# Rows broadcast by TensorE instead of through DRAM, one matmul for each mean, and another order of the attention scores, in a fused two-layer tower

## The chip, the cores and the metric

The kernel runs on one core of one Trainium2 chip. The metric is the time of one execution on the device, in microseconds (us); lower is better. The time before is 4073.68 us, the median of three runs (4072.44 to 4075.14).

## The reference

Everything is float32. The input is 32 sequences of 64 tokens; the width is 1024. After a filter stage that makes `h`, the tower runs two layers:

```python
h = tok(x)                                           # complex exponential filters
h = h + attention(layernorm(h))                      # 16 heads of 64, rotary, causal, softmax
h = h + nf4_linear(layernorm(h)) + bias              # 1024 x 1024, weights dequantized from 4 bits
h = h + mamba(layernorm(h))                          # below
h = h + lora_experts(layernorm(h))                   # 1024 x 1024 base, 8 experts of rank 16, top 2

# mamba: D = 2048 channels, N = 16 states, R = 64
u, gate = split(x @ W_in.T)                          # 1024 -> 2 x 2048
u = silu(causal_conv4(u) + conv_b)
dt, Bm, Cm = split(u @ Wx.T, [64, 80])               # 64 + 16 + 16 values for each token
dt, Bm, Cm = (rmsnorm(a) * w for a in (dt, Bm, Cm))
delta = softplus(dt @ Wdt.T + dt_bias)
state_t = exp(delta_t * A) * state_{t-1} + (delta_t * u_t) * B_t
y_t = sum over n of state_t[:, n] * C_t[n]           # needs C_t on every channel's partition
out = ((y + u * D) * silu(gate)) @ W_out.T
```

## The kernel before

The 32 sequences are worked off in 4 blocks of 8, so that a block has T = 512 tokens. Data lies with channels on the 128 partitions and tokens along the free axis. A product with a weight matrix goes by strips of 128 output channels: SyncE loads a strip's 1024 x 128 weights into `raw`, ScalarE (ACT) rounds them to float32r (`wh`, L642), GpSimd (POOL) makes the rest `wl` (L522), and TensorE (PE) adds up 24 matmuls of 128x128 weights on 512 columns in a bank of `psg` (L947): `wh` with `xh`, `wl` with `xh`, `wh` with `xl`, for 8 chunks each. A block has 98 strips. Loads and splits run up to three strips ahead of PE. Each engine works through one list of instructions in program order, and semaphores join them.

The stages of a block, with the start on PE in block 0 of the profile: attention (about 230 us; the q, k and v strips of head pair `j`, then `logits(j)`, `values(j)`, `turned` and `weighted`), the 4-bit linear (450), W_in with the convolution (502), the gate strips (593), the scan over 16 x 4 groups of states (703), W_out (1041), the last linear with the experts (1130). What the change touches:

- **The layer norms.** For norms 1, 2 and 3 of a block VectorE (DVE) keeps a running sum `hs` (the tile `xs` under another name) of the chunks of `h` as they are updated: `add_to_sum`, for chunks 0 to 6 (L1592). PE's `norm(b, L)` takes the mean by two float32 matmuls with a constant matrix: on `hs` (L1043), and, once the last chunk is updated, on chunk 7 (L1045). DVE then centres (L1547), ACT rounds (L650), and PE goes on with the next two strips together (`strip_pair`, L985, L991), in which each matmul waits for its chunk.
- **The scores.** `logits(j)` makes 16 matmuls, 8 sequences by 2 heads: 64x64 weights on 64 columns in float32 (L1098). Head `e` reads partitions 64e to 64e + 63 and writes the same partitions of bank 2 + e of `psx`. The loop over the sequences is the outer one, so the heads alternate.
- **The gate strips** `m` = 0 to 15. PE makes strip m; DVE multiplies by `rstd` (L1771); ACT takes silu (L819) and stores the result in DRAM (L822). In between, PE makes the 96 rows of dt, B and C (`prm_sums`, L1246), they are normalised, and `xs[0:96]` is ready in step 3 (`s_xs`). In step 5 PE transposes it for B (`b_columns`, L1258) and DVE makes `dgB` (L1763). In step 7 `delta(0)` runs on PE (L1173) and `soft(0)` on ACT.
- **C on all partitions.** In step 4 ACT's queue stores the 16 rows of C in DRAM (`c_store`, L804, 4 issues), and in steps 6, 8, 9 and 11 it reads each group of 4 rows back to all 128 partitions (`c_spread`, L812, 1 MB each): into `cb_lo` and `cb_hi`. POOL waits for them (`s_cb`) ahead of its first product with C (L561).
- **The W_out strips.** DVE's part is written out: 8 times an update of `h` (L1796) and, for m < 7, an `add_to_sum`.

Of the kernel before, what the change touches and what calls it, by code (L numbers as in the profile page):

```python
# [176 lines left out]
def tower(nc, ins, out, nblk=NBLK, stop=9):  # L177
    with ExitStack() as ctx:
# [9 lines left out]
        c_rows = nc.dram_tensor("c_rows", [NBLK, NQ, 1, NB * 4 * S], F32, kind="Internal").ap()  # L188
# [87 lines left out]
        with ExitStack() as c:  # L276
            cb_hi = sb("cb_hi", [P, 2, NB, 4, S], F32, c)
# [54 lines left out]
        s_z = sem("s_z")  # L332
        s_crow, s_cb = sem("s_crow"), sem("s_cb")
# [7 lines left out]
        s_dA, s_w, s_scan, s_p, s_acc, s_y = sem("s_dA"), sem("s_w"), sem("s_scan"), sem("s_p"), sem("s_acc"), sem("s_y")  # L341
        s_dgD = sem("s_dgD")
# [56 lines left out]
        def _(sp):  # L399
# [49 lines left out]
            for b in range(nblk):  # L449
# [11 lines left out]
                if stop >= 4:  # L461
# [13 lines left out]
                    for q in range(2):  # L475
                        sp.wait_ge(s_gst[q], b * (16 * (DC // 2)) + 16 * (DC // 2) + 16)
                    settle(sp)
# [37 lines left out]
        def _(pool):  # L515
# [19 lines left out]
            for b in range(nblk):  # L535
# [5 lines left out]
                if stop >= 4:  # L541
                    split_loop(b, WIN0, 8)
                    splits(b, WOUT0, WOUT0 + AHEAD)
                    for q in range(2):
                        pool.wait_ge(s_gst[q], b * (16 * (DC // 2)) + 16 * (DC // 2) + 16)
                    pool.wait_ge(s_cb, 16 * NQ * (b + 1))
# [25 lines left out]
        def _(act):  # L572
# [93 lines left out]
            for b in range(nblk):  # L666
# [51 lines left out]
                if stop >= 4:  # L718
# [81 lines left out]
                    def c_store():  # L800

                        act.wait_ge(s_xs, b + 1)
                        for k in range(NQ):
                            act.dma_start(c_rows[b, k, 0].rearrange("(b n s) -> n b s", b=NB, n=4),  # L804
                                          xs[RDT + NST + 4 * k:RDT + NST + 4 * k + 4, :].rearrange("p (b s) -> p b s", b=NB)
                                          ).then_inc(s_crow, 16)

                    def c_spread(k):

                        act.wait_ge(s_crow, 16 * NQ * (b + 1))  # L810
                        act.wait_ge(s_hst, 16 * b + 16)
                        act.dma_start((cb_lo, cb_hi)[k // 2][:, k % 2, :, :, :].rearrange("p b n s -> p (b n s)"),  # L812
                                      c_rows[b, k].to_broadcast([P, NB * 4 * S])).then_inc(s_cb, 16)

                    for m in range(DC):
# [6 lines left out]
                        act.dma_start(gates[b, m], gt[:, m % 2, :]).then_inc(s_gst[m % 2], 16)  # L822
                        if m == 1:
# [4 lines left out]
                        if m == 4:  # L828
                            c_store()
                        if m in (6, 8, 9, 11):  # L830
# [1070 lines left out]
```

## Time and profile before

| | |
|---|---|
| median of 3 runs | 4073.68 us (4072.44 to 4075.14) |
| the profiled execution | 4075.14 us, of which the span from first to last instruction is 4073.3 |
| PE, matmuls | 3868.0 us busy, 95% of the span |
| DVE | 2674.6 us, 66% |
| POOL | 2235.6 us, 55% |
| ACT | 2057.9 us, 51% |
| granted TensorE clock | mean 0.983 of full |
| DMA | 320.18 MB, mean 79 GB/s |

The first 230 us are the filter stage; then each block takes some 955 us. "Busy" of PE counts from a matmul's start to its modelled end, and consecutive matmuls overlap, so the distance from one start to the next tells more than the mean duration. One float32 matmul appears as two records, a float32r matmul as one.

### The profile page before, as it was taken

How to read it: one execution, taken by the hardware profiler on the slowest of the kernel's cores; microseconds unless marked ns; L12 is line 12 of the kernel's file. 1: busy time of each engine (PE TensorE's matmuls, PEld its weight loads, DVE VectorE, ACT ScalarE, POOL GpSimd, SP SyncE). 2: the span in 40 equal slices, each digit the busy share in tenths (PEclk: the TensorE clock that was granted, in tenths of full speed). 3: DMA queues.
4: the chain of work that ended last, by engine and by line, in shares of the span. 5: the costliest groups of instructions: out<-in, count | busy, mean ns of one | idle time of the engine just before them, and what ended most of it. 6: DMA issues, size and time to landing. Idle time of an engine off the chain costs nothing.

```text
span 4073.3 us, 59277 instructions
## 1 busy us (share of the span) xinstructions
PE 3868.0 (95%) x22816; PEld 2542.0 (62%) x22816; DVE 2674.6 (66%) x2922; ACT 2057.9 (51%) x3012; POOL 2235.6 (55%) x972
## 2 busy tenths in 40 slices
PE   4899999999999999999999999999999999999998
PEld 1568777444678777544577877644377877744466
DVE  6965562999356563799635565499835557299943
ACT  7842344777232343777433233577633234477732
POOL 0023343999533343799733434599943443389952
PEclk7999999999999999999999999999999999999999
DMA  4242234000322224200132223400132223400022
GB/s 113 78 145 83 83 113 158 10 16 15 116 99 84 73 92 153 71 16 16 66 108 99 83 68 122 143 13 16 40 109 99 78 88 104 157 29 16 15 85 73
DMA packets 96697, 320.18 MB, mean 79 GB/s; under 512 B 12353, under 2 KB 16705, under 8 KB 91841
## 3 DMA queue, kind: packets, MB, share of 16 engines
q1 hardware_dynamic: 80320, 275.70, 20.6%
q10 hardware_dynamic: 16128, 41.03, 3.0%
q8 instruction: 173, 2.83, 0.3%
q14 instruction: 76, 0.61, 0.1%
HBM read 272.51 MB, written 44.17 MB: 78 GB/s over the span
## 4 chain that ended last, share of the span: by engine, by line
PE 35%; issue 32%; DVE 20%; POOL 11%; ACT 1%; POOLq 0%; ACTq 0%; DVEq 0%
PE psg L947 20%; DVE sb_wst L1746 17%; POOL sb_wl L522 9%; PE psx L1198 4%; PE psg L1017 3%; POOL sb_wst L561 2%; PE psg L1214 2%; PE psg L1022 1%; PE psx L1246 1%; DVE psg L1719 1%; DVE psg L1718 1%; PE psg L1317 1%; PE psx L964 0%; PE psg L1173 0%; DVE sb_rt L1834 0%
## 5 line engine op out<-in xcount | busy, mean ns | idle before, releaser
L522 POOL TENSOR_TENSOR sb_wl<-sb_raw,sb_wh 128x1024 fp32r<-128x1024 f32 x388 | 959.1, 2476 | 1760.0 <-ACT sb_wh L642 1759.7
L1746 DVE TENSOR_TENSOR_SCAN sb_wst<-sb_dA,psx 128x1024 f32<-128x1024 f32 x512 | 1130.2, 2268 | 9.4 <-PE psx L1198 7.4
L642 ACT ACTIVATE sb_wh<-sb_raw 128x1024 fp32r<-128x1024 f32 x388 | 407.5, 1053 | 558.7 <-PE psg L947 227.6
L784 ACT ACTIVATE sb_dA<-sb_dlt,sb_a_sb 128x504 f32<-128x504 f32 x1024 | 647.0, 705 | 51.8 <-DVE sb_wst L1746 49.6
L1198 PEld LDWEIGHTS psx<-sb_dgB,sb_duT 64*128 64x128 f32 x4096 | 360.4, 188 | 462.5 <-DVE sb_wst L1746 323.4
L1198 PE MATMUL psx<-sb_dgB,sb_duT 64*128 64x256 f32 x4096 | 587.4, 406 | 51.0 <-DVE sb_wst L1746 49.4
L1214 PE MATMUL psg<-sb_wst,sb_cst 64*64 64x512 f32 x4096 | 611.6, 623 | 17.3 <-POOL sb_wst L561 16.4
L561 POOL TENSOR_TENSOR sb_wst<-sb_wst,sb_cb_hi 128x1024 f32<-128x1024 f32 x256 | 596.1, 2362 | 29.9 <-DVE sb_wst L1746 29.5
L561 POOL TENSOR_TENSOR sb_wst<-sb_wst,sb_cb_lo 128x1024 f32<-128x1024 f32 x256 | 600.7, 2371 | 10.6 <-DVE sb_wst L1746 10.2
L947 PE MATMUL psg<-sb_xh,sb_wh 128*128 128x512 f32 x2080 | 532.1, 398 | 12.6 <-POOL sb_wl L522 7.1
L947 PE MATMUL psg<-sb_xh,sb_wl 128*128 128x512 f32 x2080 | 515.6, 390 | 0.0
L947 PE MATMUL psg<-sb_xl,sb_wh 128*128 128x512 f32 x2080 | 514.0, 389 | 0.0
L947 PEld LDWEIGHTS psg<-sb_xh,sb_wh 128*128 128x128 f32 x2080 | 382.6, 188 | 107.1 <-issue 15.3
L947 PEld LDWEIGHTS psg<-sb_xh,sb_wl 128*128 128x128 f32 x2080 | 390.3, 188 | 82.5
L947 PEld LDWEIGHTS psg<-sb_xl,sb_wh 128*128 128x128 f32 x2080 | 390.6, 188 | 81.1
L1214 PEld LDWEIGHTS psg<-sb_wst,sb_cst 64*64 64x64 f32 x4096 | 125.1, 133 | 208.6 <-issue 208.4
L1771 DVE TENSOR_TENSOR psg<-psg,sb_rstd 128x512 f32<-128x512 f32 x64 | 44.8, 700 | 316.0 <-PE psg L947 316.0
L1796 DVE TENSOR_TENSOR sb_h<-sb_h,psg 128x512 f32<-128x512 f32 x32 | 22.0, 688 | 257.3 <-PE psg L947 135.5
L1708 DVE SCALAR_TENSOR_TENSOR sb_cv<-psg,sb_conv,sb_cv 128x504 f32<-128x504 f32 (+2 forms) x192 | 141.0, 735 | 27.8 <-DVE sb_cv L1706 4.1
L775 ACT ACTIVATE sb_twin<-psg 128x512 f32<-128x512 f32 x128 | 69.5, 595 | 172.1 <-PE psg L1222 172.1
L693 ACT ACTIVATE sb_ah<-sb_ao 128x512 fp32r<-128x512 f32 x32 | 20.2, 632 | 193.3 <-DVE sb_ao L1664 193.3
L650 ACT ACTIVATE sb_xh<-sb_xc 128x512 fp32r<-128x512 f32 x128 | 79.1, 618 | 76.5 <-DVE sb_xc L1547 66.6
(274 smaller groups left out, 4959.8 us busy)
## 6 DMA issues: line engine op xcount, KB each, us to landing
sb_raw<-in_w SPq DMA_DIRECT2D x360, 512.0 KB, 3.5
sb_raw<-w_ffn_dequantized SPq DMA_DIRECT2D x32, 512.0 KB, 3.3
gates<-sb_gt ACTq DMA_DIRECT2D x64, 256.0 KB, 2.2
sb_gin<-gates SPq DMA_DIRECT2D x64, 256.0 KB, 2.7
h_after_tok<-sb_h SPq DMA_DIRECT2D x4, 2048.0 KB, 8.9
sb_cb_lo<-c_rows ACTq DMA_DIRECT2D x8, 1024.0 KB, 6.3
sb_cb_hi<-c_rows ACTq DMA_DIRECT2D x8, 1024.0 KB, 7.4
sb_h<-h_after_tok SPq DMA_DIRECT2D x4, 2048.0 KB, 7.7
```

What stands on the lines that cost most here:

```text
L522: pool.tensor_tensor(rest(b, i0), raw[:, i0 % RAW, :, :], high(b, i0).bitcast(F32), ALU.subtract).then_inc(s_wl, 1)
L561: pool.tensor_tensor(x, x, cb, ALU.mult).then_inc(s_p, 1)
L642: A(high(b, i0), raw[:, i0 % RAW, :, :], ACT.Copy).then_inc(s_wh, 1)
L650: A(xh[:, k, :], xc[:, k, :], ACT.Copy).then_inc(s_xh, 1)
L775: ins_ = A(twin[:, r, :], psg[:, r, :], ACT.Copy)
L784: ins_ = A(dA[:, (m * NQ + k) % RING, :, n, 1:S], dlt[:, m % 2, :].rearrange("p (b s) -> p b s", b=NB)[:, :, 1:S], ACT.Exp, scale=a_sb[:, ...
L947: ins_ = mm(psg[:, bank, :], w_[:, s_, k, :], x_[:, k0 + k, :], start=start and n == 0, stop=stop_ and n == 3 * KC - 1)
L1017: mm(psg[:, bank, :], w_[:, slot(b, i0 + s), k, :], X[:, k + KC * s, :], start=(k == 0 and n == 0 and s == 0), stop=False)
L1198: ins_ = mm(psx[:, 2 * j + r, :].rearrange("p (a t e) -> p a t e", a=8, e=2)[:, :, :, e], duT[r0:r0 + 64, m % 2, i * P:(i + 1) * P], dgB[r ...
L1214: ins_ = mm(psg[64 * c:64 * c + 64, r, :], C("fold")[r0:r0 + 64, :], wst[r0:r0 + 64, (m * NQ + k) % RING, :, 2 * half + c, :], start=(k == ...
L1708: ins_ = stt(y[:, :, d:S], x[:, :, 0:S - d], tap(3 - d), y[:, :, d:S], ALU.mult, ALU.add)
L1746: v.tensor_tensor_scan(wst[:, x, 4 * j:4 * j + 4, :, :].rearrange("p b n s -> p (b n s)"), dA[:, x, 4 * j:4 * j + 4, :, :].rearrange("p b ...
```

## The change

1. `c_store`, `c_spread` and the DRAM tensor go. In step 0 ACT writes a matrix `pick` of 16 selecting weights (96 x 16 x 128, one activation, float32r). In step 4 ACT rounds `xs[0:96]` to `xsh` and DVE makes the rest `xsl`. After the strips of steps 5 to 8, PE's `c_rows(k)` makes four rows of C each: for each row two float32r matmuls, `pick[n]` with `xsh` and with `xsl`, 96x128 on 512 columns, into one of the four banks of `psx`. ACT copies the even ones to `cb_lo` or `cb_hi`, DVE the odd ones (128x512 each). A bank is used again when it has been copied. PE's `b_columns` waits for `xsl` instead of `xs`. PE, SyncE and POOL wait for all copies ahead of the scan stage, DVE for all of `c_rows` ahead of the memset in step 9.
2. `norm(b, L)`: `add_to_sum` also takes chunk 7, and PE makes one float32 matmul on `hs` after it, in place of two.
3. `logits(j)`: the loop over the heads becomes the outer one.
4. DVE's part of the W_out strips becomes a hardware loop of 4 turns by 2 strips, with chunk numbers and semaphore values from a register.

```diff
-                    def c_store():
-                        act.wait_ge(s_xs, b + 1)
-                        for k in range(NQ):
-                            act.dma_start(c_rows[b, k, 0].rearrange("(b n s) -> n b s", b=NB, n=4),
-                                          xs[RDT + NST + 4 * k:RDT + NST + 4 * k + 4, :].rearrange("p (b s) -> p b s", b=NB)
-                                          ).then_inc(s_crow, 16)
-                    def c_spread(k):
-                        act.wait_ge(s_crow, 16 * NQ * (b + 1))
-                        act.wait_ge(s_hst, 16 * b + 16)
-                        act.dma_start((cb_lo, cb_hi)[k // 2][:, k % 2, :, :, :].rearrange("p b n s -> p (b n s)"),
-                                      c_rows[b, k].to_broadcast([P, NB * 4 * S])).then_inc(s_cb, 16)
+                    def prm_high():
+                        act.wait_ge(s_xs, b + 1)
+                        A(xsh[0:PRM, :], xs[0:PRM, :], ACT.Copy).then_inc(s_xsh, 1)
+                    def spread_even(k):
+                        act.wait_ge(s_hst, 16 * b + 16)
+                        for n in (4 * k, 4 * k + 2):
+                            act.wait_ge(s_bcm, b * NST + n + 1)
+                            A((cb_lo, cb_hi)[n // 8][:, n // 4 % 2, :, n % 4, :],
+                              psx[:, n % 4, :].rearrange("p (b s) -> p b s", b=NB), ACT.Copy).then_inc(s_bc[0], 1)
...
+                        if m == 0:
+                            A(pick[0:PRM, :, :], C("ident", RDT + NST, NST)[0:PRM, :].unsqueeze(2).to_broadcast([PRM, NST, P]),
+                              ACT.Copy).then_inc(s_pick, 1)
...
-                            c_store()
-                        if m in (6, 8, 9, 11):
-                            c_spread((6, 8, 9, 11).index(m))
+                            prm_high()
+                        if 5 <= m <= 8:
+                            spread_even(m - 5)
...
             def norm(b, L):
-                pe.wait_ge(s_hs, (3 * b + L) * KC)
-                mm(psx[:, 0, :], C("mean"), hs[:, :], start=True, stop=False)
-                pe.wait_ge(s_upd, b * UPDS + L * 8 + CR_UPD)
-                mm(psx[:, 0, :], C("mean"), h[:, KC - 1, :], start=False, stop=True).then_inc(s_mean, 1)
+                pe.wait_ge(s_hs, (3 * b + L) * (KC + 1))
+                mm(psx[:, 0, :], C("mean"), hs[:, :], start=True, stop=True).then_inc(s_mean, 1)
...
-                        for bb in range(NB):
-                            for e in range(2):
+                        for e in range(2):
+                            for bb in range(NB):
                                 r0 = 64 * e
...
-                        pe.wait_ge(s_xs, b + 1)
+                        pe.wait_ge(s_xsl, b + 1)
...
+                    def c_rows(k):
+                        if k == 0:
+                            pe.wait_ge(s_pick, b + 1)
+                        for n in range(4 * k, 4 * k + 4):
+                            if n >= 4:
+                                pe.wait_ge(s_bc[n % 2], b * (NST // 2) + (n - 4) // 2 + 1)
+                            mm(psx[:, n % 4, :], pick[0:PRM, n, :], xsh[0:PRM, :], start=True, stop=False)
+                            mm(psx[:, n % 4, :], pick[0:PRM, n, :], xsl[0:PRM, :], start=False, stop=True).then_inc(s_bcm, 1)
...
+                        if 5 <= m <= 8:
+                            c_rows(m - 5)
...
+                    for q in range(2):
+                        pe.wait_ge(s_bc[q], b * (NST // 2) + NST // 2)
                     drives(0, 0)
...
-                        if L is not None and m < KC - 1:
+                        if L is not None:
                             add_to_sum(b, L, m)
...
+                    def prm_low():
+                        v.wait_ge(s_xsh, b + 1)
+                        tt(xsl[0:PRM, :], xs[0:PRM, :], xsh[0:PRM, :].bitcast(F32), ALU.subtract).then_inc(s_xsl, 1)
...
+                    def spread_odd(k):
+                        v.wait_ge(s_hst, 16 * b + 16)
+                        for n in (4 * k + 1, 4 * k + 3):
+                            v.wait_ge(s_bcm, b * NST + n + 1)
+                            v.tensor_copy((cb_lo, cb_hi)[n // 8][:, n // 4 % 2, :, n % 4, :],
+                                          psx[:, n % 4, :].rearrange("p (b s) -> p b s", b=NB)).then_inc(s_bc[1], 1)
...
+                        if m == 4:
+                            prm_low()
+                        if 5 <= m <= 8:
+                            spread_odd(m - 5)
                         if m == 5:
                             diagonals()
                         if m == 9:
+                            v.wait_ge(s_bcm, b * NST + NST)
...
-                    for m in range(KC):
-                        v.wait_ge(s_strip, strip_done(b, m * 2 + 1 + WOUT0))
-                        tt(hk(m), hk(m), psg[:, m % 2, :], ALU.add).then_inc(s_upd, 1)
-                        if m < KC - 1:
+                    with loop(v, 4) as jj:
+                        for q in range(2):
+                            m = jj * 2 + q
+                            v.wait_ge(s_strip, strip_done(b, m * 2 + 1 + WOUT0))
+                            tt(hk(m), hk(m), psg[:, q, :], ALU.add).then_inc(s_upd, 1)
                             add_to_sum(b, 3, m)
```

## Rows read from the trace of the kernel before

**Rows 1.** The page: busy us, share of the span and instructions of each engine.

```profile
PE 3868.0 (95%) x22816; PEld 2542.0 (62%) x22816; DVE 2674.6 (66%) x2922; ACT 2057.9 (51%) x3012; POOL 2235.6 (55%) x972
```

**Rows 2.** Gate stage, blocks 0, 3: length, busy PE PEld DVE ACT POOL; PEclk; DMA.

```profile
628.00:703.00 75.00, 75.00 (x331) 59.98 (x329) 20.17 (x31) 39.68 (x50) 28.70 (x12) 1.00 0.55 193
...
3495.00:3569.00 74.00, 74.00 (x328) 59.67 (x327) 19.58 (x31) 39.46 (x49) 28.70 (x12) 1.00 0.56 195
```

**Rows 3.** A stretch of the attention stage, block 0; columns as above.

```profile
270.00:400.00 130.00, 130.00 (x976) 105.83 (x976) 77.48 (x145) 36.55 (x49) 51.46 (x20) 1.00 0.26 86
```

**Rows 4.** Gate stage in order of time, PE: start, us, line, what.

```profile
645.10 0.60 PE L1258 MATMUL psg<-sb_cst,sb_xs 96*128 96x96 f32 x4
...
649.24 1.98 PE L947 MATMUL psg<-sb_xl,sb_wh 128*128 128x512 f32 x8
651.05 1.98 PE L947 MATMUL psg<-sb_xh,sb_wh 128*128 128x512 f32 x8
```

**Rows 5.** Gate stage, ACT and DVE: groups from 640 to 700 us.

```profile
L819 ACT ACTIVATE sb_gt<-psg 128x512 f32<-128x512 f32 x11 | 6.6, 598 | 20.7 <-DVE psg L1771 20.7
...
L1771 DVE TENSOR_TENSOR psg<-psg,sb_rstd 128x512 f32<-128x512 f32 x11 | 7.7, 700 | 44.3 <-PE psg L947 44.3
```

**Rows 6.** POOL's first work for the scan stage; DMA issues of the gate stage.

```profile
708.46 0.15 POOL L548 MEMSET sb_dA<- 128x32 f32 x1 [1.72 <-DMA gates<-sb_gt]
...
sb_cb_lo<-c_rows ACTq DMA_DIRECT2D x2, 1024.0 KB, 5.8
```

**Rows 7.** Attention in order of time, PE: the scores, the transposes behind them.

```profile
304.00 1.15 PE L1098 MATMUL psx<-sb_kc,sb_qc 64*64 64x64 f32 x32
...
305.07 0.66 PE L1107 MATMUL psg<-sb_cst,sb_vT 128*128 128x128 f32 x4
...
305.49 2.09 PE L947 MATMUL psg<-sb_xh,sb_wh 128*128 128x512 f32 x8
```

**Rows 8.** PE groups of the kernel: shapes, count, busy us, mean ns.

```profile
L1098 PE MATMUL psx<-sb_kc,sb_qc 64*64 64x64 f32 x1024 | 36.7, 221 | 0.0
```

**Rows 9.** Small matmuls on the whole array, and PE behind them, in order of time.

```profile
1154.76 0.95 PE L1348 MATMUL psx<-sb_cst,sb_tA 128*128 128x8 f32 x8
1155.56 0.96 PE L947 MATMUL psg<-sb_xh,sb_wh 128*128 128x512 f32 x3
```

**Rows 10.** Norm 1 of block 0, in order of time.

```profile
449.04 1.02 PE L1043 MATMUL psx<-sb_xs,sb_cst 128*128 128x512 f32 x2
449.24 0.69 DVE L1608 TENSOR_TENSOR sb_h<-sb_hT,psg 128x512 f32<-128x512 f32 x1 [4.03 <-PE psg L947]
...
449.98 1.13 PE L1045 MATMUL psx<-sb_h,sb_cst 128*128 128x512 f32 x2
```

**Rows 11.** Norm 2 of block 0, in order of time, to PE's variance matmul.

```profile
500.95 0.75 DVE L1611 SCALAR_TENSOR_TENSOR sb_h<-psg,sb_bias,sb_h 128x512 f32<-128x512 f32 x1
...
501.75 1.13 PE L1045 MATMUL psx<-sb_h,sb_cst 128*128 128x512 f32 x2 [0.72 <-DVE sb_h L1611]
...
516.50 1.02 PE L976 MATMUL psx<-sb_tA,sb_cst 128*128 128x512 f32 x2
```

**Rows 12.** The same two PE steps in block 1, in order of time.

```profile
1457.60 1.12 PE L1045 MATMUL psx<-sb_h,sb_cst 128*128 128x512 f32 x2 [0.72 <-DVE sb_h L1611]
...
1471.37 1.02 PE L976 MATMUL psx<-sb_tA,sb_cst 128*128 128x512 f32 x2
```

**Rows 13.** Stretches behind norm 2, blocks 0, 1 and 2; columns as in rows 2.

```profile
504.00:507.00 3.00, 2.52 (x6) 2.07 (x7) 3.00 (x6) 3.00 (x7) 0.00 (x0) 0.50 0.00 0
1460.00:1463.00 3.00, 2.67 (x11) 1.93 (x12) 3.00 (x6) 3.00 (x7) 0.00 (x0) 1.00 0.02 5
2416.00:2419.00 3.00, 3.00 (x8) 2.38 (x9) 3.00 (x6) 3.00 (x7) 0.00 (x0) 0.54 0.00 0
```

**Rows 14.** Two of the 84 `add_to_sum` on DVE, in order of time.

```profile
439.08 0.69 DVE L1592 TENSOR_TENSOR sb_xs<-sb_xs,sb_h 128x512 f32<-128x512 f32 x1
...
496.29 2.56 DVE L1592 TENSOR_TENSOR sb_xs<-sb_xs,sb_h 128x512 f32<-128x512 f32 x1
```

More of the change, by code:

```diff
@@ L187, in tower @@
         gates = nc.dram_tensor("gates", [NBLK, DC, P, T], F32, kind="Internal").ap()
-        c_rows = nc.dram_tensor("c_rows", [NBLK, NQ, 1, NB * 4 * S], F32, kind="Internal").ap()
         cst = sb("cst", [P, NCONST])
@@ L276, in tower @@
         with ExitStack() as c:
+            sb("over_a", [P, 2 * KC, T], F32, c)
+            xsh = sb("xsh", [P, T], F32R, c)
+            xsl = sb("xsl", [P, T], F32R, c)
+            pick = sb("pick", [P, NST, P], F32R, c)
+        with ExitStack() as c:
             cb_hi = sb("cb_hi", [P, 2, NB, 4, S], F32, c)
@@ L331, in tower @@
         s_prm, s_prms, s_prmA, s_xs = sem("s_prm"), sem("s_prms"), sem("s_prmA"), sem("s_xs")
-        s_z = sem("s_z")
-        s_crow, s_cb = sem("s_crow"), sem("s_cb")
+        s_pick, s_bcm, s_z = sem("s_pick"), sem("s_bcm"), sem("s_z")
+        s_bc = [sem("s_bc_even"), sem("s_bc_odd")]
         s_bt, s_dgB = sem("s_bt"), sem("s_dgB")
@@ L341, in tower @@
         s_dA, s_w, s_scan, s_p, s_acc, s_y = sem("s_dA"), sem("s_w"), sem("s_scan"), sem("s_p"), sem("s_acc"), sem("s_y")
+        s_xsh, s_xsl = sem("s_xsh"), sem("s_xsl")
         s_dgD = sem("s_dgD")
@@ L476, in _ @@
                         sp.wait_ge(s_gst[q], b * (16 * (DC // 2)) + 16 * (DC // 2) + 16)
+                        sp.wait_ge(s_bc[q], b * (NST // 2) + NST // 2)
                     settle(sp)
@@ L544, in _ @@
                     for q in range(2):
+                        pool.wait_ge(s_bc[q], b * (NST // 2) + NST // 2)
                         pool.wait_ge(s_gst[q], b * (16 * (DC // 2)) + 16 * (DC // 2) + 16)
-                    pool.wait_ge(s_cb, 16 * NQ * (b + 1))
                     settle(pool)
@@ L1590, in add_to_sum @@
                 v.wait_ge(s_upd, b * UPDS + (L - 1) * 8 + m + 1 + CR_UPD)
-                v.wait_ge(s_hs, (3 * b + L - 1) * KC + m + 1)
+                v.wait_ge(s_hs, (3 * b + L - 1) * (KC + 1) + m + 1)
                 tt(hs[:, :], hs[:, :], hk(m), ALU.add).then_inc(s_hs, 1)
```

## The prediction

> **What bounds the kernel now.** I read the page first. PE has matmuls in flight for 95% of the span, no other engine has two thirds [rows 1]. That is an average, so I read next, by stretches of time, the two stages in which the change gives PE work. In the gate stage PE is busy for the whole of each stretch, at full clock, in all four blocks, while DVE, ACT and POOL are busy for a quarter to a half [rows 2]. In the attention stage it is the same in all four: 130.00 of 130 us [rows 3]. The reader is to see that what PE gets more of there is paid in full, and that what leaves the DMA queues or ACT there gives nothing back: no load and no split makes PE wait. Last I read in order of time the places where PE does wait, the norms. The executions are alike from block to block, so a cost found in one block counts four times.
>
> **C by TensorE.** Per block PE gets 16 rows x 2 = 32 float32r matmuls of 512 columns. The strips give the price: eight of them start between 649.24 and 651.05, when the next strip begins, 0.226 us each [rows 4]. 32 x 0.226 = 7.2 us per block, **29 us** in all. Weights of 96 rows in place of 128 change nothing in the 512 columns that are streamed; as bounds I take 27 and 32 us. ACT gets the rounding (0.6 us), eight copies and `pick`. A copy out of PSUM costs what silu does, 0.60 us, and DVE's what its multiplication does, 0.70 [rows 5]. `pick` is 2048 elements for each partition, four times 0.60, about 2.4 us at most. For each strip of steps 5 to 8 that makes 1.2 us on ACT and 1.4 on DVE. What covers them is idle time: ACT waits 20.7 us for 11 silus, 1.9 for each, and DVE 44.3 us for 11 multiplications, 4.0 each [rows 5]. In step 5 DVE also makes `dgB` behind the copies, and its next multiplication may be some 0.3 us late; PE needs that bank only a strip later. Weights are split three strips ahead. So copies and splits stay hidden; were the cover gone, PE would wait for a bank for at most about one copy and one split, 2 us for each of `c_rows(1)` to `(3)`.
>
> What is removed was hidden as well. PE never waited for it [rows 2], and the 1 MB read-backs, 5.8 us from issue to landing, end long before POOL starts on the scan; POOL's last wait there, 1.72 us, is for the last gate store, not for C [rows 6]. Value: nothing. If something of that 1.72 us were owed to the traffic, it would be 4 x 1.7 = 7 us at the very most.
>
> **The scores.** 16 float32 matmuls, 32 records, stand between 304.00 and 305.07 [rows 7]. The last record lasts 0.22 us [rows 8], so the other starts are spread over 1.15 - 0.22 = 0.93 us. Is that two matmuls side by side? A float32 matmul of 512 columns on the whole array keeps PE from 449.04 to about 449.9, some 0.86 us [rows 10]: 0.107 us for 64 columns, and 16 of these in a row would stream for 1.71 us. They take 0.93, so pairs run together, and the pair is head 0 and head 1, which lie on different rows and columns of the array. With the heads outermost, eight matmuls in a row use one and the same quarter. Each quarter now turns over one record every 0.93 / 16 = 0.058 us; 32 of them one after another take 1.86 us. The cost is 0.93 us for each `logits`, with 4 blocks x 8 = 32 of them **30 us**. Lower bound: pure streaming, 1.71 - 0.93 = 0.78, or against the whole 1.07 us 0.64: 20 us in all. Upper bound: the next weights can't be loaded while the quarter still streams. On the whole array eight records with only 8 columns take 1155.56 - 1154.76 = 0.80 us, 0.10 each, and they are nearly nothing but weight loads [rows 9]; half the width is 0.05, added to the 0.053 of streaming 0.103 for each record, 3.3 us for the 32: 2.4 us more, 76 us in all. I take 0.93, since the transposes behind the scores are such a case: same rows and columns each time, as much to load as to stream, and four take 305.49 - 305.07 = 0.42, 0.105 each [rows 7]. That is the streaming alone; the loads are under it.
>
> The Trainium skill ("TensorE: Matmul & The Clock Gate", section "Part 3: Packing small matmuls — row/col tiling") says that a weight load overlaps matmuls in flight only where it goes to another row group. By that the new order would come near the upper bound, by the transposes of this trace it does not, and I go by the trace; the page's case stands among the rivals.
>
> **The norms.** In norm 1 the first matmul (449.04) runs beside the update of the last chunk (449.24 + 0.69 = 449.93), and the second starts at 449.98, as soon as that is done [rows 10]. In norm 2 the update ends at 501.70 and the matmul starts at 501.75, after 0.72 us in which PE had nothing [rows 11]. So the matmul that is taken away was free. What comes in its place, DVE's eighth addition, stands between update and matmul, and everything waits for the mean: centring, rounding, the next strips. It costs 0.69 us and a gap of some 0.03 [rows 14]. Twelve times (norms 1 to 3 in four blocks): 12 x 0.72 = **9 us**. An addition beside a POOL split takes up to 2.56 us [rows 14], but at the norms POOL has no split at that moment. The loop on DVE in W_out has the waits of the last turn in registers; I give it 0.1 to 0.3 us in each block, **1 us**. Elsewhere in that stage DVE waits for strips.
>
> **The clock.** In two of four blocks, behind norm 2, where PE had stood idle before and after the matmul on chunk 7, the granted clock was at its lower level, 1.2 GHz, for about 3 us (0.50 and 0.54), in block 1 at 2.4 GHz (1.00) [rows 13]. From that matmul to the variance it is 14.75 us with the lower level (501.75 to 516.50) and 13.77 without (1457.60 to 1471.37) [rows 11, 12]: 1.0 us. Now PE is idle longer at all twelve norms, as the first matmul is gone and the addition is waited for. I expect the lower level at about seven of twelve instead of two: **5 us**, between 0 and 10.
>
> **The sum.** 29 + 30 + 9 + 1 + 5 = 74 us on the profiled execution's own 4075.1 (a span of 4073.3 and 1.8 around it): 4149. That execution was 1.5 us above the median of the runs, 4073.7, so against the median the forecast is **4148 us**, 1.8% slower. The scan stage and the rest stay as they are. Bounds with the likeliest mechanism: 27 + 20 + 8 + 0 = 55 and 32 + 38 + 10 + 10 = 90, so 4129 to 4164, where 38 is the scores' cost if each switch also costs what it does in the strips, 0.226 less a quarter of the 0.86, 0.011 us for each record (32 x 32 x 0.011 = 11, of which I count 8, since some is in today's 0.058).
>
> **The rivals.**
> - *Weights not hidden in the scores.* As worked out, 76 in place of 30: 4194 us. For it: load and matmul on one quarter have never stood in a row in this kernel. Against it: transposes and strips. Chance 0.08.
> - *The scores cost nothing*, because the pairs' gain comes from loading, not from streaming, and loading under another matmul goes on in any order. Then 44 us remain: 4118. Against it: 0.93 us is less than the 1.71 of streaming on one quarter. Chance 0.05.
> - *`c_rows` waits for its banks* behind `soft(0)` or a split on ACT in steps 6 to 8: 2 us x 3 x 4 = 24 more, 4172. It decides as soon as ACT is more than the 1.9 us late that it idles before each silu. Chance 0.05.
> - *Not slower:* the read-backs are what keeps the weight loads and POOL's start late, and without them the scan stage starts earlier in each block. To balance 74 us it would have to give 18 us in each block; POOL's wait at that place is 1.72 us [rows 6], and the gate stage holds no idle time of PE at all [rows 2]. With that most of 7 us it would be 4141, slower all the same. It would need the added matmuls to cost under 2 us for each block. Chance 0.03.
> - *The clock does more harm*, with lower-level stretches within attention or gate stage: over 4164. Chance 0.04.
>
> **How the numbers follow.** The forecast's case has 0.75. The range holds it and the nearer parts of the case with waiting banks: 4128 to 4168. Left out are the scores for nothing (0.05), the weights not hidden (0.08) and part of the waiting banks and the clock, in all under 0.2. A change under 0.2% (8 us) can't be told from none here. All cases but one are slower by more: slower 0.96, same 0.02, faster 0.02.
>
> **What would show it.** In the changed kernel's gate stage PE should still have no gap, and be 7.2 us longer in each block, with 1.8 us between the strips of steps 5 to 8. The group of the scores should last 2.0 to 2.1 us instead of 1.15, with start after start 0.058 apart. At each norm one `add_to_sum` of 0.69 us should stand between the last update and PE's only mean matmul, with PE idle some 0.7 us longer. The scan stage should keep its length. The forecast is wrong if a record of the scores is closer to 0.03 or to 0.10 us, if PE waits for ACT or DVE between strips 5 and 9, or if the clock falls at other places than the norms.

## The result and the profile after

The changed kernel takes 4150.99 us (median of 4 runs, 4146.23 to 4151.47) against 4074.41 us for the kernel before (4 runs, 4072.44 to 4078.53): ratio 1.0188, 95% interval 1.0176 to 1.0201, 76.6 us slower. The forecast was 4148 in a range from 4128 to 4168. The profiled execution has a span of 4148.3 us, 75.0 more than that of before.

The page of the changed kernel, busy time and the DMA queue that ACT issues on (packets, MB, share of the engines' span), and that queue in the kernel before:

```profile
PE 3922.9 (95%) x22920; PEld 2601.4 (63%) x22920; DVE 2708.0 (65%) x2970; ACT 2082.5 (50%) x3052; POOL 2237.8 (54%) x972
...
q10 hardware_dynamic: 13248, 24.12, 1.8%
```

```profile
q10 hardware_dynamic: 16128, 41.03, 3.0%
```

PE is busy for 54.9 us more than in [rows 1], at the same share of a longer span. Some 17 MB of traffic have gone, and PE has gained nothing by it in the average.

**C by TensorE.** Changed kernel, PE in order of time behind strip 5 of block 0:

```profile
663.74 0.40 PE L1274 MATMUL psx<-sb_xsh,sb_pick 96*128 96x512 f32 x1
663.97 0.40 PE L1275 MATMUL psx<-sb_xsl,sb_pick 96*128 96x512 f32 x1
...
665.35 0.39 PE L1275 MATMUL psx<-sb_xsl,sb_pick 96*128 96x512 f32 x1
665.58 2.00 PE L954 MATMUL psg<-sb_xh,sb_wh 128*128 128x512 f32 x8
```

Eight matmuls take 665.58 - 663.74 = 1.84 us, 0.230 each, and the next strip follows at once. The gate stage of block 1, from the means of step 2 (L1257) to the first drive of the scan (L1203, the matmuls that feed the scan), its busy time as in [rows 2], and the same two instructions in the kernel before:

```profile
1611.65 1.02 PE L1257 MATMUL psx<-sb_sq,sb_cst 96*96 96x512 f32 x2
...
1694.23 2.00 PE L1203 MATMUL psx<-sb_dgB,sb_duT 64*128 64x256 f32 x16
```

```profile
1609.00:1691.00 82.00, 82.00 (x362) 65.84 (x361) 26.36 (x40) 40.95 (x55) 30.12 (x13) 1.00 0.34 116
```

```profile
1582.72 1.02 PE L1252 MATMUL psx<-sb_sq,sb_cst 96*96 96x512 f32 x2
...
1657.92 2.00 PE L1198 MATMUL psx<-sb_dgB,sb_duT 64*128 64x256 f32 x16
```

It lasts 82.58 us in every block, against 75.20 in every block before. That is 7.38 us for 32 matmuls, 29.5 in all, and PE has no gap between these two instructions in any block: no bank and no split was waited for.

**The scores.** Changed kernel, PE in order of time, to be held against [rows 7]:

```profile
306.86 1.90 PE L1103 MATMUL psx<-sb_kc,sb_qc 64*64 64x64 f32 x32
308.68 0.66 PE L1112 MATMUL psg<-sb_cst,sb_vT 128*128 128x128 f32 x4
```

A group lasts 1.90 instead of 1.15 us; from the first to the last start it is 1.68 instead of 0.93. From the first record of a block's first group to the last record of its last group it is 139.22 us in each block, 6.11 more than the 133.11 of before: 24.4 us in all.

How the 1.68 us come about can be read too. A view over a part of a group counts the records that overlap it. Within the first head, ten records take 0.74 us, the last of them 0.218:

```profile
307.02 0.74 PE L1103 MATMUL psx<-sb_kc,sb_qc 64*64 64x64 f32 x10
```

So one starts every (0.74 - 0.218) / 9 = 0.058 us, the rate of one quarter in the kernel before. And this many are in flight (the number in brackets behind PE's busy time) in 0.01 us of the first head, of the middle and of the second head, and in the kernel before:

```profile
307.35:307.36 0.01, 0.01 (x4) 0.01 (x2) 1.00 0.00 0
307.79:307.80 0.01, 0.01 (x7) 0.01 (x5) 1.00 0.00 0
308.25:308.26 0.01, 0.01 (x4) 0.01 (x3) 1.00 0.00 0
```

```profile
304.49:304.50 0.01, 0.01 (x8) 0.01 (x4) 1.00 0.00 0
```

In the middle both heads run at once. By the starts of single records the second head begins 0.754 us after the first one did; the first head then has three records to start, the last at 0.923. So the group takes 0.754 + 0.923 = 1.68 us from first to last start. With no overlap it would be 0.923 + 0.058 + 0.923 = 1.90 us.

**The norms.** Changed kernel, norm 1 and norm 3 of block 0 in order of time, to be held against [rows 10]:

```profile
456.70 0.69 DVE L1627 TENSOR_TENSOR sb_h<-sb_hT,psg 128x512 f32<-128x512 f32 x1 [4.03 <-PE psg L954]
457.42 0.69 DVE L1611 TENSOR_TENSOR sb_xs<-sb_xs,sb_h 128x512 f32<-128x512 f32 x1
...
458.17 1.13 PE L1050 MATMUL psx<-sb_xs,sb_cst 128*128 128x512 f32 x2 [1.50 <-DVE sb_xs L1611]
...
1146.86 0.69 DVE L1835 TENSOR_TENSOR sb_h<-sb_h,psg 128x512 f32 x1 [8.64 <-PE psg L954]
1147.67 0.69 DVE L1611 TENSOR_TENSOR sb_xs<-sb_xs,sb_h 128x512 f32<-128x512 f32 x1
...
1148.42 1.12 PE L1050 MATMUL psx<-sb_xs,sb_cst 128*128 128x512 f32 x2 [1.71 <-DVE sb_xs L1611]
```

From the start of the last update to the mean matmul it is 1.47 us in norm 1, against 0.74 before: 0.73 for the addition. In norm 3, behind the hardware loop, update and addition start 0.81 apart in place of 0.72. Together 9.1 us in twelve norms. In norm 1 PE now idles 1.50 us ahead of the matmul.

**The clock.** Changed kernel, stretches behind norm 1 (blocks 0, 1), norm 2 (block 0) and norm 3 (block 0); the columns are those of [rows 13], the number behind the last bracket is the granted clock:

```profile
461.00:464.00 3.00, 3.00 (x8) 2.37 (x9) 3.00 (x6) 3.00 (x7) 0.00 (x0) 0.55 0.00 0
1436.00:1439.00 3.00, 3.00 (x13) 1.95 (x13) 3.00 (x6) 3.00 (x7) 0.00 (x0) 1.00 0.01 3
513.00:516.00 3.00, 1.40 (x3) 0.62 (x3) 2.18 (x4) 1.47 (x3) 0.00 (x0) 0.50 0.00 0
1151.00:1154.00 3.00, 2.85 (x7) 2.30 (x8) 3.00 (x6) 3.00 (x7) 0.00 (x0) 0.50 0.54 175
```

Behind eight of the twelve norms the clock is at its lower level, 1.2 GHz: one norm 1, all four norms 2, three norms 3. From the mean matmul to the variance matmul of norm 2 in block 0:

```profile
511.63 2.08 PE L1050 MATMUL psx<-sb_xs,sb_cst 128*128 128x512 f32 x2 [2.31 <-DVE sb_xs L1611]
...
527.41 1.02 PE L983 MATMUL psx<-sb_tA,sb_cst 128*128 128x512 f32 x2
```

15.78 us, where it was 14.75 with the lower level and 13.77 without [rows 11, 12]. Some of these norms have the lower level for twice as long as norm 2 had it before. Summed over all twelve norms this way is 12.4 us longer than before.

So the 75.0 us of the two spans are: 29.5 for C, 24.4 for the scores, 9.1 for the additions, 12.4 for the clock behind the norms, 1.3 because the first group of scores starts later (271.44 instead of 270.12, ahead of anything that was changed), less 1.7 for the rest: the scan stage and the start of W_out, where the clock's lower stretches fall differently, are 3.6 shorter in sum, the other places 1.9 longer, most of it behind the last norm.

### The profile page after: what moved, and what is told of

Read it like the earlier page. It is cut to its first block, busy times and chain, and to the rows that moved or that the text cites. A ratio compares the mean times of both kernels' runs of the same rounds, so it can differ in the third digit from the quotient of the medians.

```text
span 4148.3 us, 59709 instructions
## 1 busy us (share of the span) xinstructions
PE 3922.9 (95%) x22920; PEld 2601.4 (63%) x22920; DVE 2708.0 (65%) x2970; ACT 2082.5 (50%) x3052; POOL 2237.8 (54%) x972
## 4 chain that ended last, share of the span: by engine, by line
PE 35%; issue 33%; DVE 20%; POOL 11%; ACT 1%; POOLq 0%; ACTq 0%; DVEq 0%
PE psg L954 20%; DVE sb_wst L1765 17%; POOL sb_wl L528 9%; PE psx L1203 4%; PE psg L1024 3%; POOL sb_wst L567 2%; PE psg L1219 2%; PE psg L1029 1%; PE psx L1251 1%; DVE psg L1738 1%; PE psg L1336 1%; DVE psg L1737 1%; PE psx L971 0%; PE psx L1274 0%; PE psx L1275 0%
## 5 line engine op out<-in xcount | busy, mean ns | idle before, releaser
L1203 PEld LDWEIGHTS psx<-sb_dgB,sb_duT 64*128 64x128 f32 x4096 | 359.5, 188 | 462.1 <-DVE sb_wst L1765 322.8
L1203 PE MATMUL psx<-sb_dgB,sb_duT 64*128 64x256 f32 x4096 | 587.1, 406 | 50.1 <-DVE sb_wst L1765 48.5
L1835 DVE TENSOR_TENSOR sb_h<-sb_h,psg 128x512 f32 x32 | 22.0, 687 | 260.6 <-PE psg L954 138.1
L1611 DVE TENSOR_TENSOR sb_xs<-sb_xs,sb_h 128x512 f32<-128x512 f32 x96 | 115.4, 1202 | 6.1
```

What stands on the lines that cost most here:

```text
L1203: ins_ = mm(psx[:, 2 * j + r, :].rearrange("p (a t e) -> p a t e", a=8, e=2)[:, :, :, e], duT[r0:r0 + 64, m % 2, i * P:(i + 1) * P], dgB[r ...
L1611: tt(hs[:, :], hs[:, :], hk(m), ALU.add).then_inc(s_hs, 1)
```

## The experiments

### One part alone: the scores

```diff
-                        for bb in range(NB):
-                            for e in range(2):
+                        for e in range(2):
+                            for bb in range(NB):
```

> The kernel before with only the loop over the heads made the outer one in the scores. By the theory of pairs (two heads' matmuls run side by side on different quarters of the array, and in the new order they stream one after another) the group of the scores goes from 0.93 us between its first and last start to 1.68, as in the changed kernel, and the time rises by 32 x 0.76 = 24 us, ratio 1.0060. Rival (the scores' part of the loss comes from something else in the changed kernel, such as the lower clock): under 10 us, ratio under 1.0025. Rival (loads not hidden): 76 us, 1.019.

Measured: 4101.82 us, ratio 1.0068 (1.0054 to 1.0081), 27.3 us. The scores alone, PE in order of time:

```profile
303.38 1.90 PE L1098 MATMUL psx<-sb_kc,sb_qc 64*64 64x64 f32 x32
305.21 0.66 PE L1107 MATMUL psg<-sb_cst,sb_vT 128*128 128x128 f32 x4
```

The same 1.90 us as in the changed kernel. 24.4 us lie within the measured interval, 10 and 76 don't: both rivals fall. In the profile most of what is above 24.4 stands at norm 2, 2.9 us in all: it has the lower clock behind it in all four blocks here, in two of four before, though the norms are the same. The weight loads of one quarter do go on under its own matmuls: load and stream together take 0.058 us for each record, where streaming alone needs 0.053 (half of the 0.107 worked out for a matmul of 64 columns).

### One part alone: C by TensorE

The kernel is the changed one with norms, scores and W_out's updates as before.

```diff
+                        if 5 <= m <= 8:
+                            c_rows(m - 5)
```

> The kernel before with only the broadcast of C by TensorE in place of the way through DRAM. By the theory of PE's list (32 matmuls at 0.23 us in each block, nothing given back) the time rises by 4 x 7.4 = 29.5 us, ratio 1.0072, and the gate stage lasts 82.6 instead of 75.2 us. Rival (the removed DMA traffic gives something back in the scan or at its start): the scan stage is shorter than 323 us by 1 us or more and the rise is under 25 us.

Measured: 4101.85 us, ratio 1.0066 (1.0052 to 1.0079), 27.3 us. The gate stage lasts 82.58 us in every block. The scan's drives last 322.9 us in the mean of the blocks, 323.3 before: 0.3 us less for each, 1.4 in all, no more than they differ from block to block (322.99 to 323.49 before). From the last drive to the last update of W_out it is 2.1 us less in all; the kernel with the norms alone and PE kept busy (below) still has the traffic, and it is 1.5 us shorter in each of the two places. So what the removed traffic gives back can't be told from nothing, and PE's list is the price.

### Half the matmuls for C

```diff
-                            mm(psx[:, n % 4, :], pick[0:PRM, n, :], xsh[0:PRM, :], start=True, stop=False)
-                            mm(psx[:, n % 4, :], pick[0:PRM, n, :], xsl[0:PRM, :], start=False, stop=True).then_inc(s_bcm, 1)
+                            mm(psx[:, n % 4, :], pick[0:PRM, n, :], xsh[0:PRM, :], start=True, stop=True).then_inc(s_bcm, 1)
```

> The broadcast of C by TensorE alone, with one matmul for each row instead of two; the rest of C behind its rounding to float32r is left out, so C is less exact. By the price of PE's list half of the 29.5 us goes: ratio 1.0035, the gate stage lasts 78.9 us instead of 82.6. Rival (PE waits for the copies of a bank, so that fewer matmuls save less): 80 us or more, ratio above 1.005.

Measured: 4086.86 us, ratio 1.0030 (1.0018 to 1.0042), 12.5 us. Its gate stage in block 1, from the same two instructions:

```profile
1580.98 1.02 PE L1259 MATMUL psx<-sb_sq,sb_cst 96*96 96x512 f32 x2
...
1659.92 2.00 PE L1205 MATMUL psx<-sb_dgB,sb_duT 64*128 64x256 f32 x16
```

78.94 us: 3.74 above 75.20 for 16 matmuls, where 32 cost 7.38. The price goes with the number of matmuls, and copies play no part.

### The read-backs of C twice

```diff
                             c_spread((6, 8, 9, 11).index(m))
+                        if m in (10, 12, 13, 14):
+                            if m == 10:
+                                act.wait_ge(s_cb, 16 * (2 * NQ * b + 3))
+                            if m == 12:
+                                act.wait_ge(s_cb, 16 * (2 * NQ * b + 5))
+                            c_spread((10, 12, 13, 14).index(m))
```

> The kernel before with each read-back of C made twice in a block (the second time in steps 10, 12, 13 and 14), so that the suspected cost of the removed DMA traffic is doubled. If what the change removed was hidden: no difference, ratio 0.999 to 1.001. If the read-backs hold up weight loads or POOL's start on the scan: 4 us or more in each block, over 1.004.

Measured: 4080.95 us over 10 runs, ratio 1.0014 (1.0005 to 1.0023), about 6 us: between the two expectations. A wait of block 1 at the gate stage (us, times, longest), and the first drive and POOL's first work for the scan there, in order of time:

```profile
ACT L848 <- DMA sb_cb_hi<-c_rows: 4.1, 1, 4.1
```

```profile
1658.26 2.00 PE L1204 MATMUL psx<-sb_dgB,sb_duT 64*128 64x256 f32 x16
...
1665.17 0.15 POOL L548 MEMSET sb_dA<- 128x32 f32 x1 [1.82 <-DMA gates<-sb_gt]
```

In blocks 1 and 2 the gate stage is 1.6 us longer, since ACT's list now holds a wait for an earlier read-back, and PE waits for ACT. The scan stage is longer as well, in all four blocks, by 0.65 to 1.5 us and 4.2 in all: POOL starts on it 6.9 us behind the first drive here, 6.1 to 8.4 in the four blocks, where it was 5.4 before. So a second round isn't hidden, and it is in part my own wait that shows. Of the second place, whether the traffic or ACT's later list holds up the gate stores that POOL waits for isn't shown. A single round held up nothing there: in the kernel with C by TensorE alone, without any of this traffic, POOL starts 5.5 us behind the first drive, no earlier than before.

### One part alone: the norms

```diff
-                mm(psx[:, 0, :], C("mean"), hs[:, :], start=True, stop=False)
-                pe.wait_ge(s_upd, b * UPDS + L * 8 + CR_UPD)
-                mm(psx[:, 0, :], C("mean"), h[:, KC - 1, :], start=False, stop=True).then_inc(s_mean, 1)
+                mm(psx[:, 0, :], C("mean"), hs[:, :], start=True, stop=True).then_inc(s_mean, 1)
...
-                        if m < KC - 1:
-                            add_to_sum(b, 3, m)
+                        add_to_sum(b, 3, m)
```

> The kernel before with only the one matmul for each mean (DVE adds the last chunk too), W_out's updates still written out. By the theory of the addition alone it rises by 12 x 0.72 = 9 us, ratio 1.0021. By the theory that PE's longer idle time also lets the clock fall behind most norms it rises by 15 to 22 us, 1.0037 to 1.0054, and the granted clock shows its lower level behind at least seven of the twelve norms.

Measured: 4110.88 us, ratio 1.0085 (1.0072 to 1.0099), 36.3 us, more than either theory gave, and far more than this part costs within the whole change. Norm 1 of block 0, PE in order of time, and stretches behind norm 1, norm 2 and at the start of W_out:

```profile
445.80 1.13 PE L1043 MATMUL psx<-sb_xs,sb_cst 128*128 128x512 f32 x2 [1.50 <-DVE sb_xs L1590]
...
448.53 0.76 PE L985 MATMUL psg<-sb_xh,sb_wh 128*128 128x512 f32 x1 [1.60 <-ACT sb_xh L650]
...
449.09 0.63 PE L985 MATMUL psg<-sb_xh,sb_wl 128*128 128x512 f32 x1
```

```profile
448.00:454.00 6.00, 5.47 (x13) 4.34 (x14) 6.00 (x11) 6.00 (x12) 0.00 (x0) 0.50 0.01 3
503.00:509.00 6.00, 5.67 (x14) 4.53 (x15) 6.00 (x11) 6.00 (x13) 0.00 (x0) 0.51 0.00 0
...
1042.00:1048.00 6.00, 5.77 (x14) 4.59 (x15) 5.88 (x10) 6.00 (x13) 0.00 (x0) 0.50 0.05 19
```

A float32r matmul lasts 0.63 us here, 0.39 elsewhere. The lower level stands behind all twelve norms and at W_out's start in each block, for 6 us and more at norms 1 and 2 and at W_out, for some 3 at norm 3. From mean to variance, norms 1 and 2 take 16.0 to 16.3 us in all blocks instead of 13.8 and, in two of the eight, 14.8. From the last drive to the last update of W_out it is 8.1 us more than before in the four blocks together, though nothing but DVE's last addition was changed there.

### The same with PE kept busy

Three float32 matmuls are added at each norm; their results are not used.

```diff
+                for _ in range(2):
+                    mm(psx[:, 0, :], C("mean"), h[:, 0, :], start=True, stop=True)
                 pe.wait_ge(s_hs, (3 * b + L) * (KC + 1))
                 mm(psx[:, 0, :], C("mean"), hs[:, :], start=True, stop=True).then_inc(s_mean, 1)
+                mm(psx[:, 1, :], C("mean"), h[:, 0, :], start=True, stop=True)
```

> The kernel before with one matmul for each mean, W_out's updates written out, and the three unused matmuls at each norm. Without them this kernel took 36 us more than before, 27 us more than the added additions. By the clock theory those 27 us go with PE's idle time: 9 to 13 us above before, ratio 1.002 to 1.0035, and no lower level behind any norm. Rival (the 27 us are something else, such as the longer chain of DVE): 1.007 or more.

Measured: 4079.49 us over 11 runs, ratio 1.0014 (1.0005 to 1.0023), 5.1 us. Norm 1 of block 0, PE in order of time, the stretch behind it, and two at the start of W_out:

```profile
446.24 1.88 PE L1043 MATMUL psx<-sb_h,sb_cst 128*128 128x512 f32 x4
...
447.95 1.08 PE L1045 MATMUL psx<-sb_xs,sb_cst 128*128 128x512 f32 x2
...
448.87 1.02 PE L1046 MATMUL psx<-sb_h,sb_cst 128*128 128x512 f32 x2
...
450.63 0.47 PE L985 MATMUL psg<-sb_xh,sb_wh 128*128 128x512 f32 x1 [0.74 <-ACT sb_xh L650]
```

```profile
453.00:459.00 6.00, 6.00 (x30) 3.83 (x29) 5.83 (x10) 5.30 (x11) 0.00 (x0) 1.00 0.01 3
...
1037.00:1040.00 3.00, 2.85 (x7) 2.30 (x8) 2.96 (x5) 3.00 (x7) 0.00 (x0) 0.50 0.55 228
1041.00:1047.00 6.00, 6.00 (x28) 4.97 (x27) 5.94 (x11) 4.77 (x9) 1.15 (x1) 1.00 0.00 0
```

Three more matmuls make this kernel 31 us faster. The additions still stand on the path, only PE's idle time is shorter (0.74 in place of 1.60 us behind the mean), and the clock stays at 2.4 GHz behind all twelve norms. That is shown, then: of the 36 us some 31 were the clock, and it came back when PE was kept busy at the norms. Not all of it lay there. Of the 34.5 us between the two profiles some 24 are at the norms. Nearly 10 are at the start of W_out, where no matmul was added and PE idles for the same 1.54 us ahead of the first strip in both: in block 0 the lower level lasts some 6 us behind that without the three matmuls, some 3 with them. Why it does isn't shown.

### The changed kernel with PE kept busy

The same three matmuls, in the changed kernel.

> The changed kernel with three matmuls added at each norm whose results are not used: two float32 ones on chunk 0 ahead of PE's wait for the sum, one behind the mean. They end before PE is needed. By the theory that idle PE at the norms lets the clock fall, the lower level behind the norms goes, and the time falls by 8 to 14 us against the changed kernel, ratio to the kernel before 1.0155 to 1.017. Rival (the clock falls for another reason, or its fall costs nothing because the norms wait for ACT): no gain, 1.018 to 1.020.

Measured: 4135.59 us, ratio 1.0146 (1.0130 to 1.0161), 15 us below the changed kernel. Stretches behind norm 1 of block 0 and norm 3 of blocks 0 and 1:

```profile
460.00:463.00 3.00, 2.25 (x9) 1.35 (x8) 3.00 (x6) 2.62 (x5) 0.00 (x0) 1.00 0.00 0
1151.00:1154.00 3.00, 3.00 (x16) 1.80 (x18) 3.00 (x6) 3.00 (x7) 0.00 (x0) 1.00 0.31 126
2124.00:2127.00 3.00, 3.00 (x17) 1.55 (x17) 3.00 (x6) 3.00 (x6) 0.00 (x0) 1.00 0.00 0
```

The three matmuls win back about 15 us, somewhat more than I had expected of them. Some 2 of these the kernel before loses as well, at norm 2 (next experiment), so that the clock took about 13 us of the change's 76.6, in line with the 12.4 us summed at the norms.

### The kernel before with PE kept busy

```diff
                 mm(psx[:, 0, :], C("mean"), h[:, KC - 1, :], start=False, stop=True).then_inc(s_mean, 1)
+                mm(psx[:, 1, :], C("mean"), h[:, 0, :], start=True, stop=True)
```

> The kernel before with one float32 matmul behind each mean whose result is not used, to keep PE from idling ahead of the next strips. By the clock theory the lower level behind norm 2 goes in blocks 0 and 2, 2 us less, ratio 0.9995, at the limit of what can be measured; this is the only version here that could beat both. Rival: the added matmul delays the next strips by up to 0.3 us at each norm, ratio 1.001.

Measured: 4073.06 us over 11 runs, ratio 0.9996 (0.9987 to 1.0005). As expected by the clock theory, and not to be told from before. All norms 2 now take 13.76 us from mean to variance. Nothing that was run beats the kernel before by more than the measurement's uncertainty.

### DVE's loop in W_out

The norms alone, with the updates as a loop of 4 turns.

```diff
-                    for m in range(KC):
+                    with loop(v, 4) as jj:
+                        for q in range(2):
+                            m = jj * 2 + q
```

> As the one before, with W_out's updates on DVE as a hardware loop too. By the theory that the loop costs only register steps at its last turn: 4 x 0.1 = 0.4 us above the kernel without the loop, not to be told from none by the times; in the trace the last update of h and the addition behind it start 0.81 us apart instead of 0.72. Rival: the loop costs 1 us or more in each block by its branches (ratio 0.001 above).

Measured: 4117.82 us, ratio 1.0101 (1.0086 to 1.0117), 6.9 above the one without the loop, with intervals that overlap. The profiles settle it: their spans differ by 6.9 us too, and the first scores start at 272.01 and 265.21, 6.8 apart, ahead of any loop or norm. Behind that the stages agree; W_out's part with the loop is 91.8 us against 91.6. The loop costs 0.1 to 0.2 us in each block, and the filter stage ahead of the blocks differs by some microseconds from execution to execution.

### C and scores together

The changed kernel with norms and W_out's updates as before.

> The changed kernel with the norms and W_out's updates as before: broadcast by TensorE and the new order of the scores alone. If these two add up: 27 + 27 = 54 us, with the price of PE's list alone 24.4 + 29.5 = 54, ratio 1.013. What the norms cost within the whole change is then 4151 less this, about 22 us, although alone they cost 36. Rival (the parts disturb each other beyond the norms): outside 1.0115 to 1.0150.

Measured: 4127.66 us, ratio 1.0130 (1.0114 to 1.0145), 53.3 us: the two add up (29.5 + 24.4 = 53.9). That leaves 76.6 - 53.3 = 23.3 us for norms and loop within the whole change, against 36 to 43 alone. Why the clock is at its lower level behind all norms there and behind eight here no run tells apart. It isn't a matter only of how long PE idles, which is the same 1.50 and 1.60 us in both. Kernels whose norms are as before differ too: norm 2 has the lower level behind it in none of the four blocks with runs of two in the scores (below), in two in the kernel before, in all four with the new order of the scores.

### How far PE looks ahead in the scores

Runs of two matmuls of a head, and, in the same way, of four:

```diff
-                        for bb in range(NB):
-                            for e in range(2):
+                        for b2 in range(0, NB, 2):
+                            for e, bb in ((0, b2), (0, b2 + 1), (1, b2), (1, b2 + 1)):
```

> The kernel before with the heads changing after every second matmul of the scores instead of after every one. If matmuls start strictly in order and only the last record of one head runs beside the first of the other, a group of 32 records has 7 changes and takes about 25 steps of 0.054 us, 1.3 us from first to last start: 32 x 0.37 = 12 us more, ratio 1.003. If a longer look ahead lets the two heads run side by side in any order nearby: 0.93 us as now, ratio 1.000. If only strict alternation helps at all: 1.68 us, ratio 1.006.

> The kernel before with the heads changing after every fourth matmul of the scores. The runs of two cost nearly nothing (0.98 us from first to last start), so starts are not tied to strict alternation; the runs of eight cost 0.75 us. Theory of a short look ahead: a group lies clearly between, 1.2 to 1.5 us, 9 to 18 us more in all, ratio 1.002 to 1.0045. Rival, a look ahead that reaches four matmuls: about 1.0 us, ratio 1.000 to 1.001. Rival, it ends right behind two: 1.6 us or more, ratio 1.005 or more.

Measured, for two: 4074.52 us over 11 runs, ratio 1.0000 (0.9991 to 1.0009). For four: 4089.24 us, ratio 1.0040 (1.0025 to 1.0056). The scores in order of time, runs of two and then runs of four:

```profile
301.95 1.20 PE L1098 MATMUL psx<-sb_kc,sb_qc 64*64 64x64 f32 x32
```

```profile
301.19 1.54 PE L1098 MATMUL psx<-sb_kc,sb_qc 64*64 64x64 f32 x32
```

From first to last start: 0.93 us with the heads alternating, 0.98 in runs of two, 1.32 in runs of four, 1.68 in runs of eight (the change). My picture of strictly ordered starts, by which runs of two would take 1.3, is wrong. Single records tell how near is near enough. In runs of four, eight records of a head, the other head's first record starts at 0.288 us, 0.006 behind the fifth of the run before, with three of that run still to start (at 0.340, 0.399 and 0.457). In runs of eight it starts at 0.754, 0.006 behind the thirteenth of sixteen, again with three to go. That gives 3 x 0.288 + 0.457 = 1.32 and 0.754 + 0.923 = 1.68, what was measured. In runs of two only three records stand between the first of one head and the first of the other, so that hardly anything is lost. The records don't say whose head they are; it is read from the spacing, since two starts 0.006 us apart can't lie on one quarter, which takes 0.058 for each. Three records between is what these four orders show; other shapes were not run.

## Why the prediction was right, and where not

**What bounds the kernel.** Right. PE's time in the gate and attention stages was paid in full, and what left ACT and the DMA queues gave back nothing that could be told.

**C by TensorE.** Right: 7.2 us for each block was forecast, 7.38 measured, without a gap. The measured 0.230 us for each matmul lies between the 0.226 of the strips and my upper bound. The rival of waiting banks fell: half the matmuls cost half.

**The scores.** The mechanism was right, the term was mis-sized: 0.93 us for each group was forecast, 0.75 to 0.76 measured, 24.4 us instead of 30. I had priced a record on one quarter at 0.058 us, and that is what it takes. What I had wrong is that all 32 would come one after another. The second head starts while the first has three records to go, and some 0.2 us of each group run on both quarters as before. That the result lies near the 0.78 of my lower bound, streaming alone, is chance: I had no term for the change of heads. The rule of the Trainium skill ("TensorE: Matmul & The Clock Gate", "Part 3: Packing small matmuls — row/col tiling") that a weight load overlaps matmuls only in another row group doesn't hold for these: one row group was loaded and streamed again and again at 0.058 us for each record, 0.005 above its streaming, where load and stream in turn would take 0.103 by the estimate from [rows 9]. The transposes had said so. The mark that I had set, 2.0 to 2.1 us for a group, was missed too, at 1.90.

**The norms.** Right: 0.73 us for each addition, 0.81 from update to addition behind the loop, 9.1 us in all; the loop itself below the 1 us that I gave it.

**The clock.** Right in kind, and the term was too small. I expected the lower level behind about seven norms and got eight, but I priced each at 1.0 us, as the one case of before had it [rows 11, 12]. Five lasted twice as long and cost 2.0 to 2.6, and the sum is 12 to 13 us instead of 5, outside the 0 to 10 that I allowed. I named no case in which the lower level lasts longer at a norm, though PE was to idle longer at each.

So 4148 came within 3 us of the 4151 measured because two errors of opposite sign, 6 us too many for the scores and 7 to 8 too few for the clock, nearly cancel. That is luck. The kernel with the norms alone, where the clock took 31 us, shows how wrong the same method would have been there: it gives 9 + 5 = 14 us, and 36 were measured.

**The other side.** The rival "not slower" fell by its own number: the scan stage changed by 0.3 us in each block, where 18 would have been needed.

## What to carry to other kernels

Where TensorE has no gap, a broadcast by matmul costs its columns in full, and a round trip through DRAM that lands in time costs nothing: look for the gap before you move work. Order small matmuls so that neighbours in the list lie on different quarters of the array; here runs of two float32 matmuls were still harmless (0.98 us for 0.93), runs of four took 1.32 and runs of eight 1.68. And when work is taken off TensorE at a place where it waits anyway, look at the granted clock of the stretch behind, and of the whole kernel, since it can fall elsewhere as well: a matmul that is not needed there can be worth more than the one saved.

## What the runs showed of the hardware

- Three unneeded float32 matmuls at each of twelve norms made a kernel 31 us faster (4110.88 to 4079.49), with the granted clock at 1.00 instead of 0.50 behind them. PE had idled 1.50 us ahead of one matmul and 1.60 behind it; with 0.74 behind it the clock stayed. Nearly 10 of these us came back at a place where nothing was added. With the norms untouched, norm 2 had the lower level behind it in none to four of the four blocks, by what else was changed.
- The same 64x64 float32 matmuls took 0.93, 0.98, 1.32 and 1.68 us from first to last start for a group of 16, by run length 1, 2, 4 and 8. On one quarter a record started every 0.058 us, weight loads included. A run on the other quarter started when three records of the run before it had yet to start (at 0.288 and at 0.754 us), ahead of these three.
- The first scores start between 265.2 and 272.0 us in fourteen profiles of kernels that are alike up to there, with the granted clock of the first 250 us between 0.83 and 0.87. Differences under 7 us between two single executions of this program can come from there.
